# Folding the key-value product into the output weights, running the second tables one pass ahead, and sorting earlier

## The edit

1. Sort: keys and three of five group comparisons run before the first table eviction; ranks, bases and placements come four eviction steps earlier; two tiles are normalized at the start.
2. Mixers: the values get a 129th column of ones for each 128 columns, so that one product gives kv and the key sums.
3. Merges: kv is transposed and multiplied with the output weights once; for each tile the key sums, spread over the 64 dims of a head, give the divisor for each query element, ScalarE copies it with the small constant, VectorE takes the reciprocal of 128x512 and multiplies the queries, and the queries go straight to the folded weights. The loops are written out.
4. Second tables: normalization and transposes run a pass ahead, squares and the residual move to ScalarE, own rows are also stored as the start of the first edge sum (which is no longer cleared, nor read again in the merge).

```diff
 def order(k):                                   # front0, VectorE
-    if k == 0:
-        keys()
-    elif k < 1 + U:
-        member(k - 1)
-    elif k < 19:
-        rank(2 * (k - 6))
+    if k < 2:
+        member(3 + k)
+    elif k < 15:
+        rank(2 * (k - 2))
...
-    elif k == 22:
+    elif k == 18:
         bases(pcnt[:, 0:NT], pcnt[:, NT:2 * NT])
...
 norms(0)
+norms(1)
+keys()
+for a in range(3):
+    member(a)
```

```diff
 for c in range(KC):                             # both mixers, TensorE
     cols = slice(P * c, P * (c + 1))
-    pe.matmul(pkv[:, cols], y[:, 1, cols], v[:, cols], start=False, ...)
-    ins = pe.matmul(pks[:, c:c + 1], y[:, 1, cols], ones[:, 0:1], start=False, ...)
+    ins = pe.matmul(pkv[:, c, 0:P + 1], y[:, 1, cols], v[:, c, :], start=False, ...)
```

```diff
-def attend(pe, q, kv, ksum, po, pn):
+def turn_kv(pe, kv, ident, bank):
+    for c in range(KC):
+        ins = pe.transpose(bank[:, P * c:P * (c + 1)], kv[:, c, :], ident[:])
+    return ins
+def head_sums(pe, q, ksum, bank):
     for c in range(KC):
         cols = slice(P * c, P * (c + 1))
-        pe.matmul(po[:, cols], q[:, cols], kv[:, c, :], start=True, stop=True)
-    for c in range(KC):
-        ins = pe.matmul(pn[:, 2 * c:2 * c + 2], q[:, P * c:P * (c + 1)], ksum[:, c, :], start=True, stop=True)
+        ins = pe.matmul(bank[:, cols], ksum[:, c, :], q[:, cols], start=True, stop=True)
     return ins
...
-def norm_mixed(i, j):                           # both merges, VectorE
-    sm.did(vec.tensor_scalar(zo[:], pn[:], 1e-8, None, ALU.add))
-    sm.did(vec.reciprocal(zo[:], zo[:]))
-    vec.tensor_tensor(by_head(o[:, j, :]), by_head(po[:]), over_head(zo[:]), ALU.mult).then_inc(s_o, 1)
+def divide_queries(i, j):
+    vec.wait_ge(s_zq, n + 1)
+    vec.reciprocal(zq[:, n % 2, :], zq[:, n % 2, :]).then_inc(s_rq, 1)
+    vec.wait_ge(s_rq, n + 1)
+    vec.tensor_tensor(q[:, j, :], q[:, j, :], zq[:, n % 2, :], ALU.mult).then_inc(s_q, 1)
...
+turn_kv(pe, keep.kv, keep.ident, pk[1]).then_inc(s_kv, 1)      # TensorE, once
+sums(0, 0)
+turn(0, 0)
+for c in range(KC):
+    pe.matmul(pk[c % 2][:], kvT[:, P * c:P * (c + 1)], w_out[:, c, :], start=True, stop=True).then_inc(s_kw, 1)
 def body(i):                                    # merge0, TensorE, for each tile n
-    edges(*nxt)
-    pe.wait_ge(s_oT, n + 1)
+    sums(*nxt)
+    turn(*nxt)
+    pe.wait_ge(s_aT, n + 1)
     for c in range(KC):
-        pe.matmul(pout[j % 2][:], oT[:, j, P * c:P * (c + 1)], w_out[:, c, :], ...)
+        pe.matmul(pout[n % 2][:], aT[:, j, P * c:P * (c + 1)], W[:, c, :], ...)
+    pe.wait_ge(s_q, n + 1)
     for c in range(KC):
-        ins = pe.matmul(pout[j % 2][:], aT[:, j, P * c:P * (c + 1)], W[:, c, :], ...)
+        ins = pe.matmul(pout[n % 2][:], q[:, j, P * c:P * (c + 1)], kvw[:, c, :], ...)
     ins.then_inc(s_mm, 1)
-    mixed(*nxt)
```

```diff
 for i in range(NB):                             # tables1, TensorE
-    body(i)
+    scalars(i)
+    hidden(i)
+    destinations(i)
+    gates(i)
+    if i + 1 < NB:
+        turns(i + 1)
+    sources(i)
...
 def body(i):                                    # tables1, VectorE
+    if i + 1 < NB:
+        vec.wait_ge(s_v, NORM * (i + 2))
+        normed(i + 1)
+    if i + 2 < NB:
+        back_rows(i + 2)
     vec.wait_ge(s_g2T, 4 * (i + 1))
     vec.tensor_tensor(gated[:], xT[:, i % 2, 1:4, :], ..., ALU.mult).then_inc(s_x1, 1)
+    for j in range(U):
+        node_row(i, j)
+        if j == 1 and i + 1 < NB:
+            square_sums(i + 1)
+    if i + 2 < NB:
+        inverse_roots(i + 2)
```

More of the change, by code:

```diff
@@ L164, in clear_sums @@
 def clear_sums(act, s_z, zero, acc, width):
[L166 to L170, removed]
+    rows = acc[1].rearrange("(p r) w -> p (r w)", p=P)
+    for r in range(0, ACCR // P, 2):
+        act.dma_start(rows[:, r * width:(r + 2) * width], zero[:, 0:2 * width]).then_inc(s_z, 16)
+    act.dma_start(acc[0][NP:ACCR, :], zero[:, 0:width]).then_inc(s_z, 16)
+    return 16 * (ACCR // P // 2 + 1)
 def load_consts(nc, io, keep):
@@ L572, in _ @@
             def _(pe):
[L573 to L575 removed]
+                pe.wait_ge(s_const, 3)
+                clear_kv(pe, pkv, zeros)
                 def transposes(n):
@@ L654, in sums @@
                         cols = slice(P * c, P * (c + 1))
[L655 to L658, removed]
+                        ins = pe.matmul(pkv[:, c, 0:P + 1], y[:, 1, cols], v[:, c, :], start=False, stop=last and c % 2 == 1,
+                                        skip_group_check=True)
                     ins.then_inc(s_kv, 1)
@@ L985, in _, with over_dims, clear_kv @@
                 lead_rows(vec, s_t, keep.src, keep.count, spare, go, ints)
-def attend(pe, q, kv, ksum, po, pn):
+def over_dims(half):
+    return half[:].unsqueeze(2).broadcast_to([P, 2, DH])
+def clear_kv(pe, pkv, zeros):
+    for k in range(2):
+        pe.matmul(pkv[:, 2 * k:2 * k + 2, :].rearrange("p c n -> p (c n)"), zeros[:, 0:P], zeros[:],
+                  start=True, stop=False, skip_group_check=True)
+def turn_kv(pe, kv, ident, bank):
[3 more added lines that the diff above has]
+def head_sums(pe, q, ksum, bank):
     for c in range(KC):
         cols = slice(P * c, P * (c + 1))
-        pe.matmul(po[:, cols], q[:, cols], kv[:, c, :], start=True, stop=True)
-    for c in range(KC):
-        ins = pe.matmul(pn[:, 2 * c:2 * c + 2], q[:, P * c:P * (c + 1)], ksum[:, c, :], start=True, stop=True)
+        ins = pe.matmul(bank[:, cols], ksum[:, c, :], q[:, cols], start=True, stop=True)
     return ins
@@ L1024, in body @@
                         n = U * i + j
-                        need(sp, s_po, n - U + 1)
+                        need(sp, s_mm, n - U + 1)
                         sp.dma_start(q[:, j, :], io["qT"][n]).then_inc(s_in[j], 16)
-                passes(sp, NB, body)
+                written_out(NB, body)
             @block.gpsimd
@@ L1093, in _, with normalizers, turned @@
                 act.dma_start(W[:], io["w_ff"].rearrange("(c p) n -> p c n", p=P)).then_inc(s_w, 16)
+                def normalizers(i, j):
+                    n = U * i + j
+                    act.wait_ge(s_pn, n + 1)
+                    need(act, s_q, n - 1)
+                    act.activation(zq[:, n % 2, :], pn[n % 2][:], ACT.Copy, bias=1e-8).then_inc(s_zq, 1)
+                def turned(i, j):
+                    n = U * i + j
+                    act.wait_ge(s_ta, n + 1)
+                    need(act, s_mm, n - U + 1)
+                    act.activation(aT[:, j, :], tpa[n % 2][:], ACT.Copy).then_inc(s_aT, 1)
@@ L1099, in body @@
[L1099 to L1103, removed]
+                        nxt = (i + (j + 1) // U, (j + 1) % U)
+                        if not last_tile(U * i + j):
+                            normalizers(*nxt)
+                            turned(*nxt)
@@ L1112, in edges, with turn @@
+                def turn(i, j):
+                    n = U * i + j
                     pe.wait_ge(s_agg, n + 1)
-                    need(pe, s_aT, n)
+                    need(pe, s_aT, n - 1)
                     for c in range(KC):
                         cols = slice(P * c, P * (c + 1))
-                        ins = pe.transpose(tpa[:, cols], a[:, j, cols], keep.ident[:])
+                        ins = pe.transpose(tpa[n % 2][:, cols], a[:, j, cols], keep.ident[:])
                     ins.then_inc(s_ta, 1)
[L1119 to L1126, removed]
@@ L1128, in _ @@
-                edges(0, 0)
-                mixed(0, 0)
+                turn_kv(pe, keep.kv, keep.ident, pk[1]).then_inc(s_kv, 1)
+                sums(0, 0)
+                turn(0, 0)
                 pe.wait_ge(s_w, 32)
+                pe.wait_ge(s_kvT, 1)
+                for c in range(KC):
+                    need(pe, s_kvw, c - 1)
+                    pe.matmul(pk[c % 2][:], kvT[:, P * c:P * (c + 1)], w_out[:, c, :], start=True, stop=True).then_inc(s_kw, 1)
                 def body(i):
@@ L1598, in gathers @@
                             ).then_inc(s_back[2 * j + k], 16)
-                gathers(0)
-                def body(i):
-                    if i + 1 < NB:
-                        gathers(i + 1)
-                    for j in range(U):
-                        n = U * i + j
-                        pool.wait_ge(s_xn, n + 1)
-                        pool.tensor_tensor(keep.X[:, n, :], keep.X[:, n, :], xn[:, j, :], ALU.add).then_inc(s_res, 1)
                 for i in range(NB):
-                    body(i)
+                    gathers(i)
             @block.vector
@@ L1666, in body, with square_sums @@
-                    for j in range(U):
-                        vec.wait_ge(s_drow, U * i + j + 1)
-                        vec.tensor_copy(srow[:, j, 0:3 * P], drow[:, j, 0:3 * P]).then_inc(s_prow, 1)
+                        vec.tensor_scalar(xn[:, j, :], keep.X[:, n, :], keep.mean[:, n:n + 1], keep.rstd[:, n:n + 1],
+                                          ALU.subtract, ALU.mult).then_inc(s_xn, 1)
+                def square_sums(i):
```

(120 more changed lines are left out.)

298 lines of the change are left out of this document (147 added, 151 removed).

## What the kernel has to compute

```python
# mixer of either layer (heads of 64 dims), q and k after elu+1 or relu+scale
kv = einsum('bhnd,bhne->bhde', k, v)
k_sum = sum(k, axis=2)
out = einsum('bhnd,bhde->bhne', q, kv) / (einsum('bhnd,bhd->bhn', q, k_sum)[..., None] + EPS)
x = x + edge_network + out.reshape(N, C) @ out_w.T + out_b
...
# second layer, node tables: pre-linear, gates, node linear; self_x joins the edge sums
x0, x1 = split_irreps(xn)
n1 = sqrt(sum(x1 * x1, -1) / 3.0)
g = silu(concatenate([x0, n1], -1) @ W_g1 + b_g1) @ W_g2 + b_g2
self_x = irrep_linear(merge_irreps(g[:, :MUL], x1 * g[:, MUL:, None]), W_nd0, b_nd0, W_nd1)
out = segment_sum(edge_feat, edge_dst) + self_x
```

## Baseline

| what | value |
| --- | --- |
| median of 3 runs | 5405.67 us |
| the profiled execution, its span | 5409.32 us, 5407.2 us |
| PE, PEld, DVE, ACT, POOL busy | 85%, 46%, 68%, 38%, 57% of the span |
| PE busy, 400 to 650 us (first mixer) | 50.0 of each 50 us |
| PE busy, 1900 to 2100 us (first merge) | 50.0 of each 50 us |
| PE busy, 2550 to 2700 us (second tables) | 38.1, 33.7 and 37.2 of 50 us |
| PE busy, 2800 to 3050 us (second mixer) | 50.0 of each 50 us |
| PE busy, 5100 to 5250 us (second merge) | 50.0 of each 50 us |
| DVE busy in the same stretch | 28.1, 28.1 and 25.7 of 50 us |

### Its profile

How to read it: one execution, slowest core, us unless ns; L and a number is a source line. 1 busy time by engine, 2 the same in 40 slices (tenths; PEclk the granted TensorE clock), 3 DMA queues, 4 the chain that set the end, 5 groups by cost and what they waited for, 6 DMA issues and landing times. The chain is left out here.

```text
span 5407.2 us, 69046 instructions
## 1 busy us (share of the span) xinstructions
PE 4589.8 (85%) x17435; PEld 2475.2 (46%) x17436; DVE 3697.7 (68%) x9349; ACT 2077.3 (38%) x4487; POOL 3062.4 (57%) x2740
## 2 busy tenths in 40 slices
PE   6889988886999899597789888888888888888797
PEld 3346633232555555465556544443343343343463
DVE  6622279998999833324754488888888887878554
ACT  1112222222333211132300166666666666666310
POOL 0677767776777620123320288888888888888200
PEclk9999989998999999698899898899989998989898
DMA  4241157776666611644543499998888998988634
GB/s 148 77 145 44 44 168 210 210 210 166 193 196 194 187 40 52 228 129 139 176 156 129 148 202 205 203 206 200 201 202 199 204 203 195 203 199 200 162 104 144
DMA packets 363058, 894.86 MB, mean 165 GB/s; under 512 B 87037, under 2 KB 110188, under 8 KB 359205
## 3 DMA queue, kind: packets, MB, share of 16 engines
q0 software_dynamic: 212464, 648.99, 49.2%
q1 hardware_dynamic: 131151, 201.88, 11.1%
q10 hardware_dynamic: 19190, 41.03, 2.0%
HBM read 670.91 MB, written 221.22 MB: 165 GB/s over the span
## 5 line engine op out<-in xcount | busy, mean ns | idle before, releaser
L2028 POOL DMA_INDIRECT mid_acc<-m_out,m_il x416 | 703.8, 1692 | 142.1 <-issue 114.7
L2016 POOL DMA_INDIRECT m_drow<-mid_drow,m_ig x416 | 460.1, 1106 | 425.4 <-DMA m_ig<-in_dst_ix 290.1
L2240 PE MATMUL m_pws<-m_w,m_hid 32*128 32x512 f32 x832 | 499.8, 682 | 207.0 <-DVE m_hid L2070 180.0
L2248 PE MATMUL m_pm<-m_msg,m_same 128*128 128x512 f32 x832 | 528.3, 720 | 102.7 <-DVE m_msg L2107 64.2
L961 PE MATMUL m_pm<-m_vrow,m_same 128*128 128x512 f32 x880 | 513.5, 669 | 80.8 <-DVE m_vrow L904 79.5
L433 POOL DMA_INDIRECT mid_slots<-sort_rec,f_row x416 | 413.6, 994 | 246.5 <-issue 126.5
L888 POOL DMA_INDIRECT m_vrow<-mid_att_rows,m_ix x440 | 431.1, 980 | 167.9 <-PE m_pm L962 86.3
L2211 PEld LDWEIGHTS m_pip<-keep_ident,m_drow 128*128 128x128 f32 x2496 | 399.2, 219 | 255.3 <-issue 245.0
L2241 PE MATMUL m_pwf<-m_w,m_hid 32*128 32x512 f32 x832 | 507.4, 692 | 0.0
L735 POOL DMA_INDIRECT s_krow<-mid_att_rows,s_ix x440 | 416.0, 946 | 146.8 <-issue 123.1
L2016 POOL DMA_INDIRECT m_srow<-mid_srow,m_ig x416 | 425.9, 1024 | 126.8 <-issue 119.2
(11 more groups left out here) (386 smaller groups left out, 8981.0 us busy)
## 6 DMA issues: line engine op xcount, KB each, us to landing
x_line<-in_src_rows SPq DMA_DIRECT2D x26, 1024.0 KB, 5.2
mid_att_rows<-f_rows SPq DMA_DIRECT2D x75, 256.0 KB, 2.0
mid_ys<-e_y SPq DMA_DIRECT2D x57, 256.0 KB, 2.0
mid_acc<-e_zero ACTq DMA_DIRECT2D x26, 512.0 KB, 8.1
g_q<-mid_qT SPq DMA_DIRECT2D x50, 256.0 KB, 4.4
g_a<-mid_acc SPq DMA_DIRECT2D x50, 256.0 KB, 2.9
mid_srow<-t_srow SPq DMA_DIRECT2D x5, 2240.0 KB, 7.3
keep_w<-in_w SPq DMA_DIRECT2D x16, 512.0 KB, 8.9
```

Of the source, the lines that this page charges most:

```text
L2016: pool.indirect_dma_start(row, None, table, bass.IndirectOffsetOnAxis(ap=ig[:, k // EH, n, k % EH:k % EH + 1], axis=0),).then_inc(s_g[k % ...
L2028: pool.indirect_dma_start(io["acc1"][k % NACC], bass.IndirectOffsetOnAxis(ap=il[:, k // EH, k % EH:k % EH + 1], axis=0), out[:, k % R, :], ...
L2240: pe.matmul(pws[k % 2][:], hid[0:HID, par, cols], w_2[0:HID, :], start=True, stop=True)
L2248: pe.matmul(pm[:], same[:, k // B % 2, k % B, :], msg[:, k % 2, :], start=True, stop=True).then_inc(s_seg, 1)
```

## Timing with the edit

New time over old: 0.974, so faster.

The changed kernel took 5261.25 us (median of 4 runs, 5256.28 to 5273.22) against 5405.36 us before: a ratio of 0.974, 95% interval 0.9727 to 0.9753, or 144 us less. The forecast was 5320 us, with a range of 5285 to 5352. The direction was right; the gain was 1.7 times the 85 us of the sum.

The account below looks back on a forecast made before the run. The prediction saw no single limiter and summed consecutive stages: -17 - 20 - 25 + 2 - 25 = -85 us against 5405.7 us before, likeliest 5320 us, range 5285 to 5352.

Parts of the forecast that it names:

- Second merge: Merge after the edges: TensorE falls to 5.8 us per tile, VectorE rises to 7.0; no gain, +2 us for folding.
- Experts: Gates and experts, including the clearing of the edge sums: the forecast had no term here, 0 us.
- Second tables: Passes each 37 us: turning tiles ahead hides most TensorE idling, Pool's adds stop slowing normalizations, first pass awaits gathers; -25 us.
- First merge: TensorE without gaps at 9.6 us per tile loses about 1.2: -30 us, +5 for turning and folding kv; -25 us.
- Second mixer: TensorE busy throughout at 11.9 us per tile; removed one-column passes give 0.8 per tile, -20 us.
- First stage: Up to the scores' first gather: scatters set the end and start 1.33 tiles sooner, -17 us; shorter mixer products gain nothing.
- The rival, division in series with TensorE,: Both merges: the long reciprocal in series with TensorE adds 180 us over 50 tiles, giving 5524 us; chance of slower 0.03.

## Afterwards

### Why the forecast had the direction and missed the size

The kernel became 144 us faster because the change shortened the limiting engine or the limiting order in six stages at once. Cut by stage, the trace of the changed kernel is 35.6 us shorter in the second tables, 29.1 in the first merge, 21.7 in the second mixer, 21.2 in the second merge, 20.7 in the first stage and 15.8 in the experts. These are 144.1 together, and 8 us are given back where the code did not change; the two traced executions lie 136 us apart, the medians 144. The forecast summed 85, for 5320 us where 5261.25 was measured. Step by step:

**Second merge: the step that failed most, by 23 us.** The forecast put VectorE at 7.0 us per tile, equal to TensorE's pace before, and so expected no gain and 2 us of cost for folding; the stage became 21.2 us shorter. The mechanism was right: VectorE, with its reciprocal of 128x512, is the limit of this stage after the change, since with a reciprocal of 8 columns the pace fell from 6.16 to 5.73 us per tile and TensorE was busy throughout. The size was off. The forecast added 6.60 us of instructions and 0.4 us of gaps. The reciprocal took 3.35 us where two short ones (183 ns for 5 elements, 316 for 25) had been stretched to 3.55, and there are no gaps. VectorE's groups in this stage after the change (busy us, mean ns, idle before):

```profile
L2398 DVE RECIPROCAL g_zq<-g_zq 128x512 f32<-128x512 f32 x25 | 83.7, 3346 | 1.9 <-ACT g_zq L2438 1.9
L2412 DVE BATCH_NORM_STATS2 keep_stats<-keep_x 128x6 f32<-128x512 f32 x25 | 17.4, 694 | 0.9
L2400 DVE TENSOR_TENSOR g_q<-g_q,g_zq 128x512 f32<-128x512 f32 x25 | 17.3, 691 | 0.9
L2408 DVE TENSOR_TENSOR keep_x<-keep_x,g_pout 128x384 f32<-128x384 f32 x25 | 17.2, 690 | 0.0
L2393 DVE TENSOR_TENSOR g_a<-g_a 128x512 f32<-128x512 f32 x25 | 16.9, 677 | 25.9 <-DMA g_q<-mid_qT 25.9
L2406 DVE TENSOR_TENSOR keep_x<-keep_x,g_pout 128x128 f32<-128x128 f32 x25 | 7.0, 281 | 3.2 <-PE g_pout L2504 3.2
```

The six means add up to 6.38 us, more than the pace of 6.16, because an instruction's record can begin before the one ahead of it ends; VectorE was busy 118.6 of 120 us. The +2 us for folding was not seen either: from the last edge scatter to the first output product it took 29.9 us before and 29.1 after. The folding products ran from 4963.8 to 4968.8 us, while VectorE divided the first tile's queries (from 4963.8). Most of the gain in this stage is not the fold's: with the node's own rows loaded and added again the stage took 200.3 us and the pace was 6.82, against 205.7 and 7.01 before the change and 184.5 and 6.16 after it. The addition that the change drops is worth that much only because VectorE had become the limit.

**Experts: 15.8 us that the sum did not have.** This is the step that the forecast put at nothing: it has no term for the smaller clearing of the edge sums. ScalarE spent about 1.28 us on the issue of each of 26 stores of 512 KB, which is 410 GB/s with the DMA engines full (busy share 1.03 by the profile, 415 GB/s), and a copy that TensorE needed stood behind them, for a wait of 29.0 us. With 13 of the 26 gone, and one short store added, the wait was 13.6 us; with all 26 put back it was 29.3 us and the stage 15.2 us longer.

**Second tables: 35.6 in place of 25.** Passes went from 37.0 to 28.0 us. Two parts share this, and neither suffices alone: with the next pass's tiles turned last, passes took 32.8 us; with squares and residual back on VectorE and GpSimd, 32.1. The forecast named the first and half of the second. It also took something off for a second batch of gathers in the first pass, without a figure of its own: from the first normalization to the first store it took 23.5 us before and 28.6 after, 5.1 more. It did not see at all that the extra store of own rows would cost 12 to 15 us here: without it, passes took 25.6 us and the stage 149.7, against 165.1 in the changed kernel's trace and 161.6 and 161.8 in two others with the same second tables. ScalarE waited 10.2 us for that store to land, because the semaphore that guards its destination rows counts the store too. The stage thus gained 51 us by its new order and division of work and gave 12 to 15 back to a store.

GpSimd's part of this is told by VectorE's durations: with GpSimd adding the residual beside it, a normalization took 883 ns in the mean and 548 without, and an addition of expert rows, which reads two tiles, 1106 and 743. The Trainium skill, GPSIMD Engine Reference, section "1. Specifications", says that GpSimd shares its SBUF interfaces with VectorE and contends with VectorE instructions that are in a 2-port perf mode or have two SBUF inputs; the 1106 against 743 ns agree with that, and whether the normalization, which reads one tile, is of the first kind no run here shows.

**First merge: 29.1 in place of 25.** TensorE was the limit before and after, as forecast: cutting the reciprocal to 8 columns left the pace at 8.27 us per tile. The pace fell from 9.60 to 8.27 us per tile, 1.33 where 1.2 was forecast. The charge of 5 us for folding was too high: from the last message gather to the first output product it took 30.4 us before and 31.5 after. That the narrow products and the transposes that left account for the 1.33 is argued from the code: no run put them back.

**Second mixer: 21.7 in place of 20.** The pace fell by 0.92 us per tile (11.85 to 10.93) where 0.8 was forecast for the one-column passes that left. TensorE was busy throughout before and after, and nothing else left its loop; no run put the passes back.

**First stage: 20.7 in place of 17, for a reason that was only half right.** The forecast said that the scatters alone set the end, that they would start 17 us sooner, and that the mixer's shorter products gain nothing. They did start 16.9 us sooner (136.3 us in place of 153.2), and ran 3.7 us shorter. But they were not alone. With the sort's new order put into the kernel before, and nothing else, the scatters began 19.1 us sooner and the first gather came only 3.0 us sooner, because TensorE's last product then came at 692.7 us and the stage waited for it. With the sort's old order in the changed kernel the gain was 8.0 us (the first gather at 698.4 instead of 706.4): the products ended at 665.5 us, and the scatters, still the limit, began 4.8 us sooner and ended at 684.6 instead of 692.4. So the shorter products had no gain of their own, as forecast, but the earlier scatters were worth little without them. Before the change the last product came at 692.2 us and the last scatter at 692.4: the forecast named the two side by side and did not draw that the second needed its own relief.

**The rival, division in series with TensorE,** did not come: TensorE waited 4.8 us in all for divided queries in the second merge, and not in the first. The lead of one tile was enough.

What stays open: how much of the second tables' 51 us belongs to each part alone cannot be read off, since each was taken out only with the other left in. A third part, VectorE's 25 copies of destination rows (0.36 us each), which the change replaced by a store, was not taken out at all. And the 8 us given back outside the change were not separated from the spread of the edge stage (1973.8 to 1997.6 us).

### What to carry to other kernels

Before a gain is counted against a limiting event, look for the second event that ends within a few microseconds of it: here scatters that began 19 us sooner were worth 3.0 us while the products stayed as they were, and 20.7 us came when both were shortened. Price a store by its bytes, and then by what stands behind it: thirteen stores of 512 KB were worth 15 us at one place, because they filled the DMA engines and the issuing engine had a needed copy queued behind them, and five extra stores of 1280 KB cost 12 to 15 us at another, through a semaphore that also guarded a different buffer. When work is moved to an idle engine, write down each engine's time per tile after the move, with measured durations and without added gaps; the stage follows the largest.

### What the runs showed of the hardware

A reciprocal on VectorE took 203 ns for 8 elements per partition and 3347 ns for 512, 6.2 ns per element between them, about five times a multiplication of the same shape (691 ns). The Trainium skill, "VectorE: DVE Perf Modes", section "First, the fixed hardware budget", says that reciprocal is an iterative divide with a repeat count of 8. With the 0.96 GHz of that page's "Specifications", and a cycle for each repeat, an estimate would be 8.3 ns per element and 4.3 us for 512; the 3.35 us measured here differ, and they decide.

VectorE's instructions were issued without a gap where they did not wait: in the second merge it was busy 118.6 of 120 us although each tile's division holds a semaphore between reciprocal and multiplication, and six instructions of 6.38 us together took 6.16 us per tile.

The issue of a store can hold the engine that issues it. With 26 stores of 512 KB in a row ScalarE spent 1.27 us on one in the median and 0.36 us on the shortest, and the DMA engines were full (share 1.03, 415 GB/s).
